# The row's inverse block scales in PSUM, behind those of the two halves

## What was changed

The list of views into bank 7 gets a third one, columns 88 to 131, and the row's quantisation uses its first 32 columns in place of the SBUF tile. VectorE waits, ahead of the row's first four operations, until ScalarE has read the LayerNorm's transposes from the bank, and TensorE waits, ahead of writing the next ones, until the row's product is made.

```diff
-        ps_inv = [ps_t[:, n * NBH:(n + 1) * NBH] for n in range(2)]
+        ps_inv = [ps_t[:, n * NBH:(n + 1) * NBH] for n in range(3)]
...
                     def qx(k):
                         quantise(dve, k, hx[:, :], hx[:, :], sqx, NB, 2, hxl[:, 0, :], hxl[:, 1, :],
-                                 xq_v, lambda k: count(xq_v, n, k), pairs=True, ready=lambda: dve.wait_ge(xq_p, nth(dve, xq_p, n)))
+                                 xq_v, lambda k: count(xq_v, n, k), pairs=True, inv_ps=ps_inv[2], ready=lambda: dve.wait_ge(xq_p, nth(dve, xq_p, n)))
...
                     if runs(n):
                         dve.wait_ge(aff_p, nth(dve, aff_p, n))
+                        if runs(n5):
+                            dve.wait_ge(hT_s, nth(dve, hT_s, n5))
                         for k in range(1, 5):
                             qx(k)
...
                     if runs(q):
                         if runs(g):
                             pe.wait_ge(hq_v, nth(pe, hq_v, g, 12))
+                        if runs(later(g, 1)):
+                            pe.wait_ge(xq_v, nth(pe, xq_v, later(g, 1), 4))
                         ln1_transpose(pe, q)
```

## What the kernel has to compute

```python
def fp4_quant_dequant(x):            # _GRID 0 .5 1 1.5 2 3 4 6
    xb = x.reshape(shape[:-1] + (shape[-1] // BLOCK, BLOCK))
    scale = jnp.max(jnp.abs(xb), axis=-1, keepdims=True) / 6.0
    scale = jnp.maximum(scale, jnp.float32(1e-12))
    xn = xb / scale
    idx = jnp.searchsorted(_MID, jnp.abs(xn))
    q = _GRID[idx] * jnp.sign(xn) * scale
...
h = _layernorm(x, axis=-1) * (1 + ca) + sa
x = x + ga * attention(h)
h = _layernorm(x, axis=-1) * (1 + cb) + sb
gate, y = fp4_linear(h, w_gate), fp4_linear(h, w_up)
x = x + gb * fp4_linear(silu(gate) * y, w_down)
```

## Where the time went without the edit

| what | us |
|---|---|
| median of 3 runs | 2383.34 |
| lowest and highest | 2381.4, 2383.67 |
| the profiled execution's own time | 2382.26 |
| its span | 2380.6 |
| TensorE matmul busy | 2161.6 (91%) |
| VectorE busy | 2145.7 (90%) |
| ScalarE busy | 1338.2 (56%) |
| GpSimd busy | 1316.7 (55%) |

### One profiled run, no edit

The page is one execution under the profiler, slowest core; times in us unless marked ns, Lnnn a source line. Parts: engine busy times, 40 slices in busy tenths (PEclk is TensorE's granted clock), DMA queues, the critical chain, the costliest instruction groups (busy, mean ns, idle before and its releaser), DMA issues.

```text
span 2380.6 us, 51622 instructions
## 1 busy us (share of the span) xinstructions
PE 2161.6 (91%) x14272; PEld 1399.9 (59%) x14272; DVE 2145.7 (90%) x3304; ACT 1338.2 (56%) x2790; POOL 1316.7 (55%) x1872
## 2 busy tenths in 40 slices
PE   4414799999999999999999999999999999999986
PEld 1313566666666666666666666666666666666643
DVE  7974899999999999999999999999999999999965
ACT  3546566665566655666566655666556665666211
POOL 6724565556555556555555556555565556655431
PEclk9656899999999999999999999999999999999998
DMA  5401122322223222322122231222222232222221
GB/s 173 165 5 40 26 54 56 79 61 52 51 56 79 65 46 51 75 65 63 42 53 76 65 54 50 70 64 62 49 53 69 65 62 48 72 55 56 52 47 42
DMA packets 302456, 146.93 MB, mean 62 GB/s; under 512 B 266928, under 2 KB 266928, under 8 KB 301112
## 3 DMA queue, kind: packets, MB, share of 16 engines
q1 hardware_dynamic: 295200, 143.01, 25.3%
q10 hardware_dynamic: 6944, 0.29, 0.2%
HBM read 63.47 MB, written 16.86 MB: 34 GB/s over the span
## 4 chain that ended last, share of the span: by engine, by line
DVE 34%; PE 29%; issue 19%; DMA 4%; ACT 2%; DVEq 2%; SPq 2%; POOL 1%; POOLq 0%; ACTq 0%
PE bank L1116 20%; PE bank L1202 8%; DVE amax L345 5%; DVE tq L353 5%; DMA h2T<-h2l 3%; DVE h L1064 3%; DVE nq L355 3%; DVE h2l L360 3%; DVE h L351 2%; DVE inv L347 2%; DVE bank L349 2%; ACT sq L365 2%; SPq L786 1%; PE bank L1132 1%; DVE ek L1096 1%
## 5 line engine op out<-in xcount | busy, mean ns | idle before, releaser
L1116 PE MATMUL bank<-w_gu,xT 128*128 128x352 f16 x6144 | 929.4, 313 | 20.6 <-DMA xT<-hxl 14.7
L1116 PEld LDWEIGHTS bank<-w_gu,xT 128*128 128x128 f16 x6144 | 600.5, 98 | 348.6 <-DMA xT<-hxl 11.8
L1116 PE MATMUL bank<-mixed,w_pr 128*128 128x256 f16 x4608 | 514.9, 273 | 12.7 <-POOL mixed L813 12.4
L1202 PE MATMUL bank<-w_dn,h2T 128*128 128x512 f16 x2112 | 481.4, 383 | 46.1 <-DMA h2T<-h2l 40.7
L1116 PEld LDWEIGHTS bank<-mixed,w_pr 128*128 128x128 f16 x4608 | 451.4, 98 | 79.7 <-ACT mixed L894 12.8
L1202 PEld LDWEIGHTS bank<-w_dn,h2T 128*128 128x128 f16 x2112 | 204.1, 99 | 299.9 <-DMA h2T<-h2l 65.4
L365 ACT ACTIVATE sq<-h 128x704 bf16<-128x704 f32 (+1 forms) x143 | 111.2, 778 | 399.2 <-DVE h L351 398.8
L388 POOL TENSOR_SCALAR st<-st 128x1 f32<-128x1 f32 x128 | 116.9, 913 | 315.3 <-DVE st L384 314.8
L287 ACT ACTIVATE before<-bank,a_before 128x128 f32<-128x128 f32 x768 | 274.6, 480 | 16.2 <-ACT before L280 12.8
L287 ACT ACTIVATE mixed<-bank,a_now 128x128 f32<-128x128 f32 x768 | 277.9, 550 | 0.0
L901 ACT ACTIVATE sg<-bank 128x352 f32<-128x352 f32 x256 | 117.6, 459 | 210.8 <-PE bank L1116 209.8
(11 more groups left out here) (117 smaller groups left out, 3110.1 us busy)
## 6 DMA issues: line engine op xcount, KB each, us to landing
xa<-in_L_attn_x_dram SPq DMA_DIRECT2D x64, 256.0 KB, 2.7
x<-in_L_attn_x_dram SPq DMA_DIRECT2D x64, 256.0 KB, 2.8
out_dram<-x SPq DMA_DIRECT2D x64, 256.0 KB, 2.1
tab<-mod_dram SPq DMA_DIRECT2D x8, 1024.0 KB, 4.7
h2T<-h2l SPq DMA_TRANSPOSE x256, 2.7
x<-in_L_wmod_dram SPq DMA_DIRECT2D x3, 1024.0 KB, 5.2
mixed<-in_L_wmod_dram SPq DMA_DIRECT2D x3, 1024.0 KB, 6.0
mixed<-in_L_ffn_w_down_dram SPq DMA_DIRECT2D x4, 704.0 KB, 5.8
```

Of the source, the lines that this page charges most:

```text
L1116: last = nc.tensor.matmul(out, left[k][a], right[k][b], start=(k == 0 and i == 0), stop=(k == n - 1 and i == 2))
L1202: last = nc.tensor.matmul(ps_o[:, :], h2T[:, a, k, :], w_dn[:, b, k, :], start=(k == 0 and i == 0), stop=(k == IC - 1 and i == 2))
```

## Measured

Change in run time: -1.5%.

The changed kernel takes 2346.28 us (median of 4 runs, 2345.05 to 2347.34), the kernel before 2382.37 us in the same session. The ratio is 0.9849, with a 95% interval of 0.9832 to 0.9867. The profiled span is 2345.7 us, where it was 2380.6 us.

A forecast was written before the change was run, and what follows sets the result against it. VectorE was taken to set the loop's pace, with TensorE's floor just below. Keeping 5.5 us a turn gave 39 us in seven turns, plus about 3 us outside: 42 us in all, so 2341 us, range 2331 to 2360.

The forecast's parts named there:

- the 0.8 us: VectorE's factor of the row's scales, written to PSUM: from 1004 ns to about 0.2 us, 0.8 us a tile saved.
- The two new waits: VectorE's ahead of the row's operations, TensorE's ahead of its LayerNorm transpose: both already covered by existing waits, no cost.
- The reciprocal and the product: VectorE's two operations behind the row's factor: reading the scales from PSUM, they should keep their times.
- Both engines nearly bind: In the loop after the change: VectorE's turn of 259.4 us is just over TensorE's 258.6 us.
- VectorE's turn of eight tiles: One turn of the loop on VectorE: falls from 265.8 us by 8 x 0.8 to 259.4 us.
- TensorE's for 258.6 us: TensorE's own floor for one turn of the loop, from 32.33 us for a tile in which it never stops.
- the sum outside the steady turns: Gains kept: 5.5 of 6.4 us in each of seven turns, 39 us, and about 3 us outside the loop.

## Review

### Why the prediction was right, and where it was off

The forecast was 2341 us, range 2331 to 2360, faster with a chance of 0.93. The kernel took 2346.28 us against 2382.37 us: 36 us faster, where 42 were forecast.

**The main cause: one VectorE operation a tile no longer waits for GpSimd.** The operation that makes the factor of the row's scales took 1.00 us for 32 columns in SBUF and takes 0.195 us into PSUM. The timeline of the kernel before, 1007 to 1014 us (start, length):

```profile
1007.64 3.40 POOL L813 TENSOR_TENSOR mixed<-mixed 128x512 f16<-128x512 f32 x3
...
1010.07 1.00 DVE L347 TENSOR_SCALAR inv<-amax 128x32 f32<-128x32 f32 x1
```

The operation began at 1010.07 us, while GpSimd (POOL) was at its third subtraction of 512 columns, and ended at 1011.07 us; GpSimd's subtractions ended at 1011.04 us. In 60 of the 64 tiles GpSimd was at work as it began, and each time it ended 0.035 to 0.041 us behind GpSimd's operation, with 0.42 to 1.01 us spent. In the last four tiles, where GpSimd was idle as it began, it took 0.18 us. The prediction got the 0.8 us by comparing this operation with its twin for the halves, whose scales lie in PSUM, and did not say where they came from. Two kernels with the scales in SBUF narrow it down: read as one run of 33 columns and written as three rows of 11, the operation took 0.19 us in the midst of GpSimd's subtractions, and the kernel 2353.10 us; with 32 columns read and every second of 64 written it took 1.005 us and the kernel 2382.85 us. So the hold depends on the form, and not on SBUF alone, and PSUM is one way out of it. The form with 33 columns also began to read at an odd column, and whether that plays a part no run shows. The Trainium skill has a rule for it in two places: the page VectorE: DVE Perf Modes, section What auto-detection actually checks, says that a one-source operation within SBUF takes a mode with two ports if the outermost counts read and written are both even or equal, and the page SBUF — State Buffer, section Who interferes with whom, that such an operation contends with GpSimd: whoever issues first has the shared ports for its whole length, and the other fully blocks. The trace agrees in each of the three SBUF forms: 32 read and 32 written, with or without gaps, were held up, 33 and 3 were not. It agrees less with a full block, since the operation ended 0.04 us behind GpSimd's and needs 0.18 us when alone. That the second port is what they contend for no run shows by itself.

**The two new waits cost nothing**, as forecast: with both waits and the scales in SBUF the kernel took 2382.42 us against 2381.97 us.

**The reciprocal and the product keep their times**, as forecast (366 and 686 ns, from 352 and 692 ns). For the product that was worth more than was thought. With the 33 columns in SBUF it began 0.36 us before GpSimd's third subtraction ended and took 0.90 us, 901 ns on average in the loop; in the changed kernel it begins 0.34 us before that end and takes 0.69 us.

**Both engines nearly bind**, as forecast, but the forecast put the longer turn on the wrong one. It took VectorE's turn of eight tiles for 259.4 us and TensorE's for 258.6 us. In the result a turn takes 259.3 us over the last six. TensorE goes at its floor of 32.33 us a tile but for a stop of 0.4 to 1.2 us near each edge of the loop, which its 258.6 us had left out, and the chain of waits is TensorE's by 86%. With another 0.19 us a tile taken from VectorE (its reciprocal made for one column only) these six turns were 1.8 us longer in all, not shorter. With one more reduction on VectorE, 0.59 us a tile, a turn took 262.9 us and the kernel 2369.48 us, so VectorE has next to no room. Which of the two is ahead had no effect on the sum.

That 259.4 came so near 259.3 is in part luck. The turn of the kernel before was read from one stretch, 265.8 us, where six turns took 265.2 on average. Against that, VectorE won less than the factor shows, 42.4 us of busy time where 64 x 0.8 is 51: the mixing sum, which reads two tiles of SBUF, took 1893 ns on average over 400 to 2150 us, up from 1758, or 1.1 us a turn. In the changed kernel it began at 992.50 us, 0.43 us ahead of the end of a GpSimd subtraction, and took 2.05 us; before, the overlap was about 0.1 us and it took 1.76. With the added reduction the overlap was about 0.1 us again, and the sum took 1758 ns. VectorE runs ahead now, and meets GpSimd elsewhere.

**The step that was mis-sized is the sum outside the steady turns.** The prediction kept 5.5 us in each of seven turns and 3 us outside the loop. Six turns gave 35.3 us, 5.9 each, a little more. The first gave 2.9 us: it took only 262.5 us before. No edge of the loop stands ahead of it, and its first three tiles took 32.3, 32.7 and 33.3 us, where the three behind the first edge took 33.8, 33.6 and 33.0. Outside, 3 us more were forecast and 3.3 us were lost, 0.6 at the start and 2.7 at the end. The loss at the end is TensorE's clock: eighteen matmuls of a down product took 6.90 us, most of them at a granted clock of 0.50, where they had taken 4.06 us at full speed; the kernel before had its slow spell some microseconds earlier in that tile, over matmuls that a wait followed anyhow. In the kernel with 33 columns in SBUF the same eighteen took 4.06 us behind an equally long wait of 3.33 us, so this is the luck of where the slow spell falls, not a price of the change. One turn was read from the trace and multiplied by seven; the first turn's smaller gain (2.9 where 5.5 was counted) could have been read from the same timeline, the loss at the end could not.

### What to carry to other kernels

When one operation takes five times as long as its twin of nearly the same shape, look at what GpSimd does at that moment, above all at whether both end together; the cure may be PSUM, or another shape; here 33 columns read and three rows of 11 written did it, and 32 and 32 did not. Then ask what sets the pace once the time is saved: here TensorE stood only 0.8 us a tile behind VectorE, and another 0.19 us a tile taken from VectorE gained nothing. A saving on one engine also moves its other work against its neighbours: here 0.135 us a tile went back to the mixing sum. The bank, for which the next writer waited anyway because of other users, took one more user for nothing.

### What was not expected of the hardware

The same tensor_scalar on one engine and in one memory took 1.005 us with 32 columns read and every second of 64 written, and 0.188 us with 33 read and three rows of 11 written, beside the same work of GpSimd. An operation with two inputs in SBUF was stretched as well, by 0.21 us where it met 0.36 us of a GpSimd subtraction, and not at all with one of the inputs in PSUM. And two reductions on VectorE with no wait between them overlapped: 0.68 us long, 0.59 us apart.
